# A gated cross-attention and mixture-of-experts layer: where and by which engine the expert weights are split into two parts

## What was changed

Two weight slots (experts 1 and 2) get memory of their own, which is live during attention; the other five (3 to 7) lie over the query and value weights, the transposed key weights and the context. The early splits move: expert 1 behind the third group of values, expert 2 behind the last, 3 and 4 where 1 and 2 were, 5 and the small part of 6 after the last scores and ahead of the standard deviation. ScalarE makes the leading parts of experts 6 and 7 by copies; GpSimd subtracts, for expert 7 once x is normalised. The scratch for dynamic DMA is set to 1024 bytes.

```diff
@@ -56,7 +56,9 @@
 HT = [(0, P), (P, P), (2 * P, HID - 2 * P)]
 NE = NR + 1
 WCOLS = 2 * HID + 3 * D
-EARLY = 3
+SPARE = 2
+OVER = NE - 1 - SPARE
+ACT_SPLITS = (NE - 2, NE - 1)
 RAW = 2
 PASSES = ((0, 0), (1, 0), (0, 1))
 SCORE_PASSES = ((0, 0), (0, 1), (1, 0))
@@ -169,6 +171,7 @@
     wr_raw, wr = sb("wr_raw", [P, NE]), sb("wr", [P, 2, NE], F32R)
     rb, wr_bias = sb("rb", [P, NE]), sb("wr_bias", [P, NE])
     vstage = sb("vstage", [P, 2, BANK])
+    w_spare = sb("w_spare", [P, SPARE, 2, WCOLS], F32R)
 
 
     wq_raw, wk_raw, wv_raw = (sb(n, [P, H * DH], F32, raw_only) for n in ("wq_raw", "wk_raw", "wv_raw"))
@@ -196,9 +199,8 @@
     den = sb("den", [P, 2, QT, 2], F32, attn_only)
     dsum, drec, rden = (sb(n, [P, 2, QT], F32, attn_only) for n in ("dsum", "drec", "rden"))
     attn_only.close()
-    w_mid = sb("w_mid", [P, EARLY - 1, 2, WCOLS], F32R, ffn_late)
-    sb("mid_pad", [P, 6 * H * DH - (EARLY - 1) * 2 * WCOLS], F32, ffn_late)
-    w_late = sb("w_late", [P, NE - EARLY, 2, WCOLS], F32R, ffn_late)
+    w_over = sb("w_over", [P, OVER, 2, WCOLS], F32R, ffn_late)
+    sb("over_pad", [P, 6 * H * DH + 2 * SKE + 6 * SQ - OVER * 2 * WCOLS], F32, ffn_late)
     yT = sb("yT", [P, 2, SQ], F32, ffn_late)
     silu, hid = sb("silu", [P, 2, 3, SQ], F32, ffn_late), sb("hid", [P, 2, 3, SQ], F32, ffn_late)
     hs = sb("hs", [P, 2, 2, 3, SQ], F32R, ffn_late)
@@ -235,7 +237,7 @@
         sem(n) for n in ("scores", "chunk_max", "neg_max", "max_ready", "exp_done"))
     den_step, rden_ready = sem("den_step"), sem("rden_ready")
     pv_done, o_ready, acc_done = sem("pv_done"), sem("o_ready"), sem("acc_done")
-    we_hi, we_lo = sem("we_hi"), sem("we_lo")
+    we_hi, we_lo, act_hi = sem("we_hi"), sem("we_lo"), sem("act_hi")
     xn2_ps, xn2_hi, xn2_lo, logit_ps, route_step, sig_in, sig_exp = (
         sem(n) for n in ("xn2_ps", "xn2_hi", "xn2_lo", "logit_ps", "route_step", "sig_in", "sig_exp"))
     gu_mm, silu_done, hid_done, h_hi, h_lo, down_mm, y_done, stored = (
@@ -252,7 +254,7 @@
     WLOADS = 5 * 16
 
     def expert(e):
-        return w_first if e == 0 else w_mid[:, e - 1] if e < EARLY else w_late[:, e - EARLY]
+        return w_first if e == 0 else w_spare[:, e - 1] if e <= SPARE else w_over[:, e - 1 - SPARE]
 
     def ffn_banks(k):
 
@@ -399,12 +401,15 @@
 
         def split_expert(e):
             k, w = e % RAW, expert(e)
-            pool.wait_ge(we_loaded[k], WLOADS * (e // RAW + 1))
             full, tail = slice(0, 2 * HID + 2 * D), slice(2 * HID + 2 * D, WCOLS)
             n = HT[2][1]
-            pool.tensor_tensor(w[:, 0, full], w_raw[:, k, full], ones[:, 0:1].to_broadcast([P, 2 * HID + 2 * D]), ALU.mult)
-            pool.tensor_tensor(w[0:n, 0, tail], w_raw[0:n, k, tail], ones[0:n, 0:D], ALU.mult).then_inc(we_hi, 1)
-            pool.wait_ge(we_hi, e + 1)
+            if e in ACT_SPLITS:
+                pool.wait_ge(act_hi, ACT_SPLITS.index(e) + 1)
+            else:
+                pool.wait_ge(we_loaded[k], WLOADS * (e // RAW + 1))
+                pool.tensor_tensor(w[:, 0, full], w_raw[:, k, full], ones[:, 0:1].to_broadcast([P, 2 * HID + 2 * D]), ALU.mult)
+                pool.tensor_tensor(w[0:n, 0, tail], w_raw[0:n, k, tail], ones[0:n, 0:D], ALU.mult).then_inc(we_hi, 1)
+                pool.wait_ge(we_hi, e + 1)
             pool.tensor_tensor(w[:, 1, full], w_raw[:, k, full], w[:, 0, full].bitcast(F32), ALU.subtract)
             pool.tensor_tensor(w[0:n, 1, tail], w_raw[0:n, k, tail], w[0:n, 0, tail].bitcast(F32), ALU.subtract).then_inc(we_lo, 1)
 
@@ -433,18 +438,21 @@
                 pool.wait_ge(pool_step, steps[0])
                 two_parts(wr[:, 0, :], wr[:, 1, :], wr_bias[:, :], ones[:, 0:NE], wr_split)
                 split_expert(0)
-
-        pool.wait_ge(qo_full, QO_AT[("V", H // QH - 1, len(V_GROUPS) - 1)] + 1)
-        split_expert(1)
+            if q == 2:
+                split_expert(1)
+        split_expert(2)
+
+        pool.wait_ge(qo_full, max(QO_AT[("V", H // QH - 1, len(V_GROUPS) - 1)], QO_AT[("qp", NP - 1)]) + 1)
+        split_expert(3)
         pool.wait_ge(qo_full, QO_AT[("qA", H - 1)] + 1)
-        split_expert(2)
+        split_expert(4)
 
         pool.wait_ge(scores, 8 * H)
-        for e in range(EARLY, NE):
-            if e == EARLY + 1:
-                inverse_deviation(2 * (QT * 2 + 1))
-                pool.wait_ge(qo_free, freed(("o", H - 1)))
-            split_expert(e)
+        split_expert(5)
+        split_expert(6)
+        inverse_deviation(2 * (QT * 2 + 1))
+        pool.wait_ge(xn_ready, 2 * QT)
+        split_expert(7)
 
 
     @block.scalar
@@ -592,9 +600,20 @@
                 wkT_hi(2)
         probs_hi(H - 1, 3)
         copy_o(H - 2)
+        def expert_hi(e):
+            k, w = e % RAW, expert(e)
+            full, tail = slice(0, 2 * HID + 2 * D), slice(2 * HID + 2 * D, WCOLS)
+            n = HT[2][1]
+            act.wait_ge(we_loaded[k], WLOADS * (e // RAW + 1))
+            act.activation(w[:, 0, full], w_raw[:, k, full], ACT.Copy)
+            act.activation(w[0:n, 0, tail], w_raw[0:n, k, tail], ACT.Copy).then_inc(act_hi, 1)
+
         for g in (4, *DRAIN):
             probs_hi(H - 1, g)
+        act.wait_ge(scores, 8 * H)
+        expert_hi(ACT_SPLITS[0])
         copy_o(H - 1)
+        expert_hi(ACT_SPLITS[1])
 
 
         act.wait_ge(xn2_ps, 1)
@@ -1367,7 +1386,7 @@
     import concourse.bacc as bacc
     from concourse.bass_utils import run_bass_kernel_spmd
 
-    nc = bacc.Bacc("TRN2", target_bir_lowering=False, num_devices=1)
+    nc = bacc.Bacc("TRN2", target_bir_lowering=False, num_devices=1, dynamic_dma_scratch_size=1024)
     cores, args = [{} for _ in range(NCORES)], []
     for name in INPUTS:
         a = np.ascontiguousarray(inputs[name])
```

## The program it belongs to

```python
def reference(x, ctx, g_xattn, g_ffn, ...):
    x = x + tanh(g_xattn) * xattn(layernorm(x), ctx, Wq, bq, Wk, bk, Wv, bv, Wo, bo)
    x = x + tanh(g_ffn) * ffn(layernorm(x), shared_gate, ..., Wr, routing_bias)

def xattn(xq, xkv, ...):
    q, k, v = xq @ Wq + bq, xkv @ Wk + bk, xkv @ Wv + bv
    probs = softmax(q / sqrt(64) @ k.T)
    return (probs @ v) @ Wo + bo

def expert(x, wg, wu, wd):
    return silu(x @ wg) * (x @ wu) @ wd

def ffn(x, ...):
    probs = sigmoid(x @ Wr * routing_bias)
    scores, idx = top_k(probs, 2)
    weights = scores / scores.sum(-1), placed at idx, else 0
    return expert(x, shared) + sum_e expert(x, routed[e]) * weights[e]
```

## The kernel as it stood

| what | before |
|---|---|
| median of 3 runs | 279.85 us (278.06 to 280.23) |
| profiled execution, its span (slowest core) | 278.9 us |
| spans of the 8 cores | 272.2 to 278.9 us |
| TensorE busy | 260.2 us (93%) |
| VectorE busy | 217.1 us (78%) |
| ScalarE busy | 172.9 us (62%) |
| GpSimd busy | 113.7 us (41%) |
| granted TensorE clock 228 to 236 us | 1.00 of full speed |
| granted TensorE clock 238.5 to 248 us | 0.69 of full speed |
| TensorE busy in 248 to 259 us | 6.35 of 11.00 us |

### Its profile

How to read it: one execution, slowest core, us unless ns; L and a number is a source line. 1 busy time by engine, 2 the same in 40 slices (tenths; PEclk the granted TensorE clock), 3 DMA queues, 4 the chain that set the end, 5 groups by cost and what they waited for, 6 DMA issues and landing times.

```text
span 278.9 us, 5247 instructions; the slowest of 8 cores (272.2 to 278.9 us)
## 1 busy us (share of the span) xinstructions
PE 260.2 (93%) x1835; PEld 239.1 (86%) x1835; DVE 217.1 (78%) x520; ACT 172.9 (62%) x364; POOL 113.7 (41%) x122
## 2 busy tenths in 40 slices
PE   5879999999999999999999999999999996985995
PEld 4678789999999999999999999999888894974994
DVE  2536998878887977878798878787788995699775
ACT  2315766767677776867767777777666761532562
POOL 4258971324150924233310506062606245995000
PEclk9968999999999999999999999999999999599799
DMA  4995000000230020000000000000110220220000
GB/s 127 169 213 84 0 2 4 0 2 0 71 86 0 4 78 2 1 2 0 0 2 1 2 0 2 0 4 0 46 35 0 80 78 0 80 78 0 4 0 20
DMA packets 11657, 8.91 MB, mean 32 GB/s; under 512 B 1566, under 2 KB 11120, under 8 KB 11632
## 3 DMA queue, kind: packets, MB, share of 16 engines
q1 hardware_dynamic: 11312, 8.44, 12.9%
q10 hardware_dynamic: 320, 0.14, 0.2%
HBM read 8.45 MB, written 0.13 MB: 31 GB/s over the span
## 4 chain that ended last, share of the span: by engine, by line
PE 79%; DVE 8%; DMA 4%; issue 3%; ACT 2%; POOL 2%; SPq 1%; DVEq 0%; POOLq 0%
PE S L1020 25%; PE PV L1165 16%; PE T L1142 15%; PE QO L1020 9%; PE S L1301 5%; DMA ctx_raw<-in_ctx 4%; PE QO L1175 2%; PE T L1301 2%; PE PV L1333 1%; DVE route L918 1%; DVE route L907 1%; DVE cmax L735 1%; DVE probsT L731 1%; POOL w_late L408 1%; PE QO L1333 1%
## 5 line engine op out<-in xcount | busy, mean ns | idle before, releaser
L1020 PE MATMUL S<-ctxT,qT 128*128 128x512 f32 (+2 forms) x384 | 90.7, 366 | 0.6 <-ACT probs L530 0.6
L735 DVE TENSOR_REDUCE cmax<-S 128x1 f32<-128x512 f32 (+2 forms) x128 | 70.2, 568 | 17.7 <-PE S L1020 16.0
L516 ACT ACTIVATE probsT<-T 128x512 fp32r<-128x512 f32 x94 | 56.3, 600 | 42.9 <-PE T L1142 42.8
L1020 PEld LDWEIGHTS S<-ctxT,qT 128*128 128x128 f32 x384 | 63.1, 194 | 7.2 <-ACT probs L530 0.8
L420 POOL TENSOR_TENSOR vs<-vstage,ones 128x512 fp32r<-128x512 f32 (+1 forms) x24 | 23.2, 968 | 101.3 <-ACT vstage L492 101.3
L1142 PE MATMUL T<-ident,probs 128*128 128x128 f32 (+1 forms) x406 | 63.1, 275 | 0.8 <-DVE probsT L731 0.5
L731 DVE TENSOR_TENSOR probsT<-T,probsT 128x512 fp32r<-128x512 f32 x94 | 62.3, 678 | 0.0
L530 ACT ACTIVATE probs<-S,shift 128x802 f32<-128x802 f32 x64 | 58.9, 927 | 0.3 <-DVE shift L749 0.3
L1165 PE MATMUL PV<-probsT,vs 128*128 128x256 f32 (+1 forms) x416 | 57.0, 284 | 0.3 <-ACT o_sb L535 0.2
L1142 PEld LDWEIGHTS T<-ident,probs 128*128 128x128 f32 (+1 forms) x406 | 48.6, 140 | 8.0 <-DVE probsT L731 0.9
L1165 PEld LDWEIGHTS PV<-probsT,vs 128*128 128x128 f32 (+1 forms) x416 | 51.4, 188 | 1.0 <-issue 0.8
(11 more groups left out here) (180 smaller groups left out, 325.5 us busy)
## 6 DMA issues: line engine op xcount, KB each, us to landing
w_raw<-in_L_ffn_routed_gate SPq DMA_DIRECT2D x7, 176.0 KB, 2.4
w_raw<-in_L_ffn_routed_up SPq DMA_DIRECT2D x7, 176.0 KB, 2.4
wo<-in_L_xattn_Wo SPq DMA_DIRECT2D x2, 512.0 KB, 11.5
w_raw<-in_L_ffn_routed_down SPq DMA_DIRECT2D x14, 64.0 KB, 2.2
ctx_raw<-in_ctx SPq DMA_DIRECT2D x3, 256.0 KB, 6.7
wq_raw<-in_L_xattn_Wq SPq DMA_DIRECT2D x1, 448.0 KB, 11.3
probs<-in_L_xattn_bk SPq DMA_DIRECT2D x1, 448.0 KB, 12.8
wk_raw<-in_L_xattn_Wk SPq DMA_DIRECT2D x1, 448.0 KB, 11.2
```

The costliest lines, as they stand in the source:

```text
L516: act.activation(probsT[:, n % 2, 0, kt:kt + 4, qt * P:(qt + 1) * P], bank.rearrange("p (m q) -> p m q", m=4), ACT.Copy).then_inc(signal, 1)
L735: dve.tensor_reduce(cmax[:, qt, c:c + 1], S[:, c, 0:CHUNKS[c][2]], AX.X, ALU.max).then_inc(chunk_max, 1)
L1020: last = pe.matmul(o, stationary(s), moving(m), start=start and i == 0, stop=stop and i == 2)
```

## Measured

New time over old: 0.9615, so faster.

The kernel after takes 269.02 us (median of four runs) against 280.04 us for the kernel before, a ratio of 0.9615 with a 95% interval of 0.9573 to 0.9657: by that ratio 10.8 us less. The cores of the profiled execution span 262.7 to 266.9 us.

What follows compares the result with a forecast made beforehand. VectorE's small steps, held up by GpSimd's splits in the feed-forward part with TensorE waiting, set the end. Between sums of about 6.5 and 5.8 us it took 6.3 us off the median: 273.5 us, range 271.0 to 276.3.

Steps and rivals of the forecast that it cites:

- the release of VectorE: Feed-forward part: VectorE's small SBUF operations no longer stand still beside GpSimd's splits; faster by over 1% given 0.93.
- the moved splits would cost 0.3 us inside attention: Attention, about 143 and 200 us: 5.0 us splits fall where GpSimd idles and TensorE sets the pace; VectorE hold-ups 0.3 us.
- The 1.75 us step: Between score chunks: a 0.22 us VectorE step that a split stretched to 1.75 us, read from the profile before.
- The 283 us: Early splits stop VectorE some five times in attention, smaller DMA scratch delays first context loads; slower by over 1% given 0.02.
- The second sum: From first silu at about 238.9 us, expert steps, routing and lowered clock give 273.1 us, 5.8 us below profiled 278.9.
- The step of 3.4 us: Feed-forward part: time per expert, read late in the stage from silu at 267.93 and 271.34 us, taken seven times.
- The 1.5 us for the routing steps: Feed-forward part: routing operations add 1.5 us to the seven expert steps counted from the first silu.
- The 1.5 us for a lowered clock: Feed-forward part: lowered TensorE clock adds 1.5 us; before, 0.69 was granted from 238.5 to 248 us.
- The first sum, 6.5 us: Path that sets the end: 1.7 us of normalising x plus 2.8 and 2.0 us of routing, about 6.5 us.
- three stretches: Chain of waits beside splits: normalising x, 1.7 us of its 2.21; routing pairs of 3.36 and 2.56 us, 2.8 and 2.0.
- the 0.54 us pair: Chain of waits: a routing pair with no split in its way, taken as the undisturbed length, 0.54 us.
- ScalarE's leading parts: Leading parts of the last two experts made on idle ScalarE, leaving one expert's small part split behind normalised x.

## Afterwards

### Why the gain was larger than predicted

**The cause of the 10.8 us.** Before, GpSimd split four expert weights behind the second layernorm's standard deviation, 20 us of large operations with their inputs in SBUF, and many operations of VectorE with inputs in SBUF, some of the smallest among them, were held until a GpSimd operation beside them ended. VectorE became the bottleneck, and TensorE starved behind it: it was idle for 4.65 of the 10 us from 248 to 258 us, and ran at a granted clock of 0.69 from 238.7 to 248 us. The change moves these splits ahead of that stage, which shrinks from 45.1 to 33.7 us (standard deviation to end, mean of the eight cores); about 1 us of the 11.4 us is lost again in attention. With as much unread splitting work given back at the old place and everything else of the change kept, the stage took 45.3 us and the kernel 281.5 us, against 269.02 us without it and 280.0 us before. Twenty fills over the same stage, 19.1 us of GpSimd that reads no SBUF tensor, cost nothing (268.63 us): so it is not GpSimd's being busy or its writing, and what is left is its reading beside VectorE's.

The Trainium skill, page "SBUF — State Buffer", section "Who interferes with whom", says that GpSimd shares a pair of SBUF ports with VectorE, held as an exclusive lock, and that a VectorE instruction with two SBUF inputs contends with a GpSimd instruction that reads SBUF but not with one that only writes it. The traces agree: the 96x256 subtraction with two SBUF inputs takes 2.35 us beside the unread splits and 0.41 us beside the fills.

**That the kernel would be faster, through the release of VectorE: right.** xn fell from 2.21 to 0.60 us, the routing pairs from 3.36 and 2.56 us on the chain to 0.35 us each.

**That the moved splits would cost 0.3 us inside attention: too little, by about 1 us.** One of them stretched a sum of VectorE from 0.15 to 2.08 us, and TensorE waited 1.3 us for it, on every core; the mean core reached the standard deviation at 231.0 instead of 230.0 us. It fell where GpSimd had been idle, as the prediction says, but VectorE's steps there feed TensorE as well. The 1.75 us step that the prediction read near the end of attention is still there (1.76 us), and TensorE does not wait for it. The 283 us that it named as the strongest way to a slower kernel, through attention and late first loads, did not come.

**The size: too small. The prediction was 273.5 us, with 271.0 us as its lower end, and the kernel took 269.02 us.** The term that failed is the time for the experts. The second sum gave 7 steps of 3.4 us plus 1.5 us for routing and 1.5 us for a lowered clock, 26.8 us in all; measured from the first to the last silu are 21.0 us, 5.8 us less, and the first silu came at 238.4 instead of 238.9 us. (Added up, the terms of that sum give 273.3 us and not the 273.1 us that it states.) In its three parts:

- The step of 3.4 us was read from two late experts. The steps after are 2.19, 2.94, 3.33, 3.09, 2.69, 3.37 and 3.36 us, together 20.97 us instead of 23.8 us, on all eight cores within 0.02 us. Two things make the early ones short. The first silu came late within its expert, behind ScalarE's table load of 1.28 us, while TensorE ran on. And TensorE does the down products of only six experts, 1.3 us each with the transposes that go with them, in the seven steps.
- The 1.5 us for the routing steps were nothing. VectorE had that time idle: it is busy 7.76 of the 10 us from 236.9 to 246.9 us, routing included.
- The 1.5 us for a lowered clock were nothing either. After, TensorE is busy for 1.28 us of 234 to 236 us, and the clock is 1.00 (2.4 GHz) from 230 to 262 us on all eight cores. The slowest core before had 0.50 (1.2 GHz) at 238 us, after a pause in which TensorE was busy for only 0.39 us of 234 to 236 us, and again from 258 us, after it had starved; rows of before (window; its length; busy time of TensorE, its weight loads, VectorE, ScalarE and GpSimd with counts; granted clock; DMA share and GB/s):

```profile
234.00:236.00 2.00, 0.39 (x5) 0.18 (x3) 1.97 (x2) 0.00 (x0) 2.00 (x2) 1.00 0.00 0
...
238.00:240.00 2.00, 2.00 (x11) 2.00 (x11) 1.30 (x2) 1.07 (x2) 2.00 (x3) 0.50 0.12 15
```

The prediction carried over a state that was seen only behind the pauses that the change shortens or removes. A pause did not bring it every time: on core 3 of the kernel before TensorE was busy for 0.40 us of 232 to 234 us, and the clock stayed at 1.00 up to 246 us.

**The first sum, 6.5 us, priced three stretches and no more.** It took the normalising and two routing pairs from the chain at the length by which they were stretched. The subtraction of the hidden values was stretched as well (1.93 us instead of 0.41; TensorE's down products once waited 2.0 us for such a step), as was the copy of the gate (1.84 us instead of 0.22), in the kernel before:

```profile
238.79 1.84 DVE L888 TENSOR_SCALAR weight<-ones,tg 128x2 f32<-128x2 f32 x1
...
244.30 1.93 DVE L962 TENSOR_TENSOR hs<-hid,hs 96x256 fp32r<-96x256 f32 x1
...
251.73 0.98 PE L1333 MATMUL QO<-hs,w_mid 128*128 128x256 f32 x3 [1.96 <-DVE hs L962]
```

And the 0.54 us pair that it took for an undisturbed one ran partly beside a small split; undisturbed, a pair takes 0.35 us. In a stage where the held-up engine is itself the bottleneck, such time adds up whether a chain drawn back from the end names it or not: with the unread splits placed behind x, so that only this stage was held up, the kernel took 278.42 us, 9.4 us more than the kernel after, where the two routing pairs had been priced at 4.8 us.

**What the lowered clock was worth.** To save the first drop alone brings nothing while the splits stay: with the kernel before and 14 more unneeded transposes, the first products ran at full clock, a drop came later instead, and the kernel took 279.59 us, a ratio of 1.0009 (0.9974 to 1.0044). How much of the 9.4 us the drops make up was not separated from the hold-ups that they follow.

**ScalarE's leading parts.** The prediction named them as part of what clears the stage. With GpSimd making them instead, the kernel took 269.17 us. Expert 6 was done before the standard deviation either way, and 2.2 us more of splitting beside ScalarE's table load and the first silu held up nothing. The early places and the memory for them are what counts.

### What to carry to other kernels

Large GpSimd operations that read SBUF belong into a stage where VectorE works out of PSUM or has time to spare; a small step in SBUF that starts beside one can be held until it ends, here up to 2.2 us for a step of 0.2 us. Even in the better place look at what VectorE does beside each moved one: here one of them cost TensorE 1.3 us. To price their removal, compare the steps of the stage with their own undisturbed lengths, first steps and last ones apart, and don't carry over the idle time and the low clock that the hold-ups themselves made. An unread copy of the suspected work, put back into the faster kernel, tells at once whether that work or its place in the order was the cost.

### What the runs showed of the hardware that was not expected

- GpSimd that only writes is a mild neighbour: beside 20 fills of 128x960 (0.96 us each) the two-input operations of VectorE kept their 0.41 us and 0.36 us, while a one-input operation from SBUF to SBUF went from 0.22 to 0.77 us.
- The 128x1 step in SBUF that sets the exponential's shift took 266 to 276 ns in all 32 cases on the slowest core, also within a split (at 222.69 us after, between 221.28 and 223.07 us), while a 128x2 step of the same kind was held until the split's end (1.76 us). Why one is held and the other is not was not tried.
- ScalarE copies 128x960 from SBUF into float32r in 1.0 us, where GpSimd takes 1.79 us.
